# Two heads of an attention unit at partitions 0 and 64, and a new order of matmuls in a step

## What was changed

In the first attention `qs` and `ks` lose their second plane and their rows of zeros. Head 0 lies at partitions 0 to 31 with its maxima at row 32, and head 1 at partitions 64 to 95 with its maxima at row 96. Row matmuls contract over 32 rows and key matmuls over 33. Its loads are split per head, and the eight memsets that zeroed the buffers are gone. The second attention keeps its layout. In both, a step now goes rows, keys, rows, values, and then the same again; the list of row items alternates the heads, and the head that a pair of keys begins with is the other one than that of the row item ahead of it.

```diff
-WIDE = [m for m in ROWS if m[3] == CH]
-SLIM = [m for m in ROWS if m[3] < CH]
+WIDE = [m for two in zip(*[[m for m in ROWS if m[3] == CH and m[0] == a] for a in range(2)]) for m in two]
+SLIM = [m for two in zip(*[[m for m in ROWS if m[3] < CH and m[0] == a] for a in (1, 0)]) for m in two]
 ROWS = [m for two in zip(WIDE, SLIM) for m in two]
...
-    KR = 3 * HD
-    LOADS = 7 if exact else 3
+    KR = 3 * HD if exact else HD
+    LOADS = 7 if exact else 5
+    WIDTH = 2 if exact else 1
...
-        qs = [a_.sb(f"qs{u}", [P, 2, SEQ], DT) for u in range(SLOTS)]
-        ks = [a_.sb(f"ks{u}", [P, 2, SEQ], DT) for u in range(SLOTS)]
+        qs = [a_.sb(f"qs{u}", [P, WIDTH, SEQ], DT) for u in range(SLOTS)]
+        ks = [a_.sb(f"ks{u}", [P, WIDTH, SEQ], DT) for u in range(SLOTS)]
...
+        def head(a, rows):
+            return (slice(0, rows), a) if exact else (slice(2 * HD * a, 2 * HD * a + rows), 0)
+
+        def row_of(a):
+            return (slice(KR, KR + 1), a) if exact else (slice(2 * HD * a + KR, 2 * HD * a + KR + 1), 0)
...
+                    else:
+                        for a in range(2):
+                            for dst, first in ((qs[u], 0), (ks[u], D)):
+                                sp.dma_start(dst[2 * HD * a:2 * HD * a + HD, 0, :],
+                                             QK[0, bass.ds(first + row0 + a * HD, HD), bass.ds(b0, SEQ)]
+                                             ).then_inc(s_ld[u], 16)
...
-                if not exact:
-                    for u in range(SLOTS):
-                        sp.wait_ge(s_zero[u], 2)
...
-                    last = nc.tensor.matmul(pS[:, slot, 0:w], qs[u][0:KR, a, i * P:(i + 1) * P],
-                                            ks[u][0:KR, a, half * CH:half * CH + w],
+                    rows, at = head(a, KR)
+                    last = nc.tensor.matmul(pS[:, slot, 0:w], qs[u][rows, at, i * P:(i + 1) * P],
+                                            ks[u][rows, at, half * CH:half * CH + w],
...
-                    for a in range(2):
-                        last = nc.tensor.matmul(pA[:, n % 2, a, 0:w], ks[u][0:KR + 1, a, j * P:(j + 1) * P],
-                                                qs[u][0:KR + 1, a, q0:q0 + w], start=True, stop=True)
+                    for a in (lead, 1 - lead):
+                        rows, at = head(a, KR + 1)
+                        last = nc.tensor.matmul(pA[:, n % 2, a, 0:w], ks[u][rows, at, j * P:(j + 1) * P],
+                                                qs[u][rows, at, q0:q0 + w], start=True, stop=True)
...
+                def next_keys(r, u, n, more, lead):
+                    if n < NKEY:
+                        keys(r, u, n, lead)
+                    elif more >= 1:
+                        keys(*unit(r, u, 1), n - NKEY, lead)
+
                 def step(r, u, more):
 
                     for n in range(0, NKEY, 2):
                         items = [i for i in rows_at(n) if i[0] <= more]
-                        if n == NKEY // 2 and more >= 1:
-                            turn_maxima(*unit(r, u, 1))
+                        turn = n == NKEY // 2 and more >= 1
                         for i in range(2):
-                            for by, idx in items[i:i + 1]:
+                            lead = 1 - ROWS[rows_at(n)[2 * i][1]][0]
+                            if turn and i == 0:
+                                next_keys(r, u, n + 2, more, lead)
+                                turn_maxima(*unit(r, u, 1))
+                            for by, idx in items[2 * i:2 * i + 1]:
                                 row_item(*unit(r, u, by), idx)
-                            if n + 2 < NKEY:
-                                keys(r, u, n + 2 + i)
-                            elif more >= 1:
-                                keys(*unit(r, u, 1), n + 2 + i - NKEY)
-                        for by, idx in items[2:]:
-                            row_item(*unit(r, u, by), idx)
-                        times_v(r, u, n)
-                        times_v(r, u, n + 1)
+                            if not (turn and i == 0):
+                                next_keys(r, u, n + 2 + i, more, lead)
+                            for by, idx in items[2 * i + 1:2 * i + 2]:
+                                row_item(*unit(r, u, by), idx)
+                            times_v(r, u, n + i)
...
-                if not exact:
-                    for u in range(SLOTS):
-                        for buf in (qs[u], ks[u]):
-                            nc.vector.memset(buf[:, :, :], 0.0).then_inc(s_zero[u], 1)
```

More of the change, by code:

```diff
@@ L531, in attend_pairs @@
         s_init = a_.sem("init")
-        s_zero = [a_.sem(f"zero{u}") for u in range(SLOTS)]
         s_sm = a_.sem("sums")
@@ L560, in load @@
                     row0, b0 = (g % PER_BATCH) * (2 * HD), (g // PER_BATCH) * SEQ
[L561 to L565, removed]
+                    if exact:
+                        for p, row, kp in [(0, 0, 0), (0, HD, 1), (1, 2 * HD, 0)]:
+                            for dst, part, first in ((qs[u], p, 0), (ks[u], kp, D)):
+                                sp.dma_start(dst[row:row + HD, :, :],
+                                             QK[part, bass.ds(first + row0, 2 * HD), bass.ds(b0, SEQ)]
+                                             .rearrange("(a d) n -> d a n", a=2)).then_inc(s_ld[u], 16)
+                    else:
[4 more added lines that the diff above has]
+                                             ).then_inc(s_ld[u], 16)
                     sp.dma_start(vt[u][:, :, :],
@@ L573, in put_maxima @@
                     for a in range(2):
-                        sp.dma_start(qs[u][KR:KR + 1, a, :],
+                        rows, at = row_of(a)
+                        sp.dma_start(qs[u][rows, at, :],
                                      mT[QT * a:QT * (a + 1), u % 2, :]).then_inc(s_row[u], 16)
@@ L638, in _ @@
                 for u in range(SLOTS):
-                    if not exact:
-                        pool.wait_ge(s_zero[u], 2)
-                    pool.wait_ge(s_init, 1 + u)
-                    nc.gpsimd.memset(ks[u][KR:KR + 1, :, :], MS).then_inc(s_init, 1)
+                    for a in range(2):
+                        rows, at = row_of(a)
+                        pool.wait_ge(s_init, 1 + 2 * u + a)
+                        nc.gpsimd.memset(ks[u][rows, at, :], MS).then_inc(s_init, 1)
                 pool.sem_inc(s_rs, 16)
@@ L688, in turn_maxima, with keys @@
                     nc.tensor.transpose(pS[0:2 * QT, (u * USES + NROW) % 2, 0:P], mm_[:, :], identf[:, :]).then_inc(s_s, 1)
-                def keys(r, u, n):
+                def keys(r, u, n, lead=0):
                     c, j, q0, w, first, final = KEYS[n]
@@ L738, in _ @@
                     row_item(0, 1, idx)
-                pe.wait_ge(s_init, 1 + SLOTS)
+                pe.wait_ge(s_init, 1 + 2 * SLOTS)
                 keys(0, 0, 0)
```

## What the kernel has to compute

```python
# first attention, bfloat16
coef = jnp.einsum('bhqd,bhkd->bhqk', q_h, k_h) / scale
coef = jnp.where(causal[None, None], coef, -inf)
attn = jax.nn.softmax(coef, axis=-1)
att_h = jnp.einsum('bhqk,bhkd->bhqd', attn, v_h)
...
# second attention, float32 (its names for q and k are swapped)
scores = jnp.einsum('bsnh,btnh->bnst', k, q) / math.sqrt(HEAD_SIZE)
scores = jnp.triu(scores) + -10000.0 * jnp.tril(ones, k=-1)
attn = jax.nn.softmax(scores, axis=2)
out = jnp.einsum('bnkq,bknh->bqnh', attn, v)
```

## The kernel as it stood

| | |
|---|---|
| median of 3 runs | 3377.35 us (3374.3 to 3382.55) |
| the profiled execution | 3379.56 us, span 3377.9 us |
| busy over the span | PE 84%, DVE 60%, ACT 43%, POOL 27% |
| first attention | from about 189 us to about 740 us |
| second attention | from about 1775 us to about 2340 us |
| PE on `pS`, `pA`, `pO`, both attentions | L675 490.0 us, L679 230.7 us, L697 373.5 us, L711 384.8 us |
| DVE, row maxima (L792) | 788.7 us |
| ACT, exponentials (L757) | 580.4 us |

### One profiled run, no edit

The page is one execution under the profiler, slowest core; times in us unless marked ns, Lnnn a source line. Parts: engine busy times, 40 slices in busy tenths (PEclk is TensorE's granted clock), DMA queues, the critical chain, the costliest instruction groups (busy, mean ns, idle before and its releaser), DMA issues. The chain is left out here.

```text
span 3377.9 us, 52319 instructions
## 1 busy us (share of the span) xinstructions
PE 2824.1 (84%) x16767; PEld 1300.7 (39%) x16808; DVE 2027.9 (60%) x4130; ACT 1446.2 (43%) x2105; POOL 922.7 (27%) x1108
## 2 busy tenths in 40 slices
PE   4768888858999999299979999998554899999898
PEld 2323333324444444144423333332222345665333
DVE  5658888844544443334256666664655576776786
ACT  3526666642222231143325555555455215765232
POOL 2421212212333332143411111111454002221762
PEclk8869999989999999599979999999777899999899
DMA  4221111220112100323233322322874205987642
GB/s 141 80 58 46 42 49 41 49 73 26 41 53 57 38 13 13 152 76 113 93 88 69 74 64 70 73 64 58 229 233 167 109 38 184 325 301 254 219 138 100
DMA packets 236779, 347.21 MB, mean 103 GB/s; under 512 B 97512, under 2 KB 131944, under 8 KB 228049
## 3 DMA queue, kind: packets, MB, share of 16 engines
q1 hardware_dynamic: 220256, 307.60, 29.3%
q0 software_dynamic: 15360, 30.26, 3.0%
q10 hardware_dynamic: 1008, 7.34, 0.6%
HBM read 242.78 MB, written 122.16 MB: 108 GB/s over the span
## 5 line engine op out<-in xcount | busy, mean ns | idle before, releaser
L792 DVE TENSOR_REDUCE b_mx<-b_pS 128x1 f32<-128x512 f32 (+3 forms) x1536 | 788.7, 553 | 275.5 <-PE b_pS L675 206.4
L757 ACT ACTIVATE b_pt<-b_pA 128x1024 bf16<-128x1024 f32 (+7 forms) x768 | 580.4, 808 | 528.9 <-PE b_pA L697 522.5
L675 PE MATMUL b_pS<-b_ks,b_qs 96*128 96x512 bf16 (+7 forms) x1536 | 490.0, 342 | 112.2 <-DVE b_mx L792 64.4
L654 POOL TENSOR_SCALAR_AFFINE_SELECT b_pt<-b_pt 128x256 bf16<-128x256 bf16 (+1 forms) x512 | 202.8, 408 | 966.3 <-ACT b_pt L757 966.1
L711 PE MATMUL b_pO<-b_pt,b_vt 128*33 128x512 f32 (+7 forms) x2304 | 384.8, 441 | 0.2
L697 PE MATMUL b_pA<-b_qs,b_ks 97*128 97x512 f16 (+7 forms) x1536 | 373.5, 329 | 3.6 <-ACT b_pt L757 3.5
L2195 PE MATMUL m_pG<-m_xT,we 128*128 128x512 f16 x1536 | 344.9, 381 | 7.9 <-DMA m_xT<-xnt 7.9
L1283 PE MATMUL d_pG<-d_xT,Wg 128*128 128x512 bf16 x1382 | 310.3, 381 | 23.0 <-DVE d_xT L1445 21.3
L675 PEld LDWEIGHTS b_pS<-b_ks,b_qs 96*128 96x128 bf16 (+1 forms) x1536 | 148.7, 97 | 460.4 <-DVE b_mx L792 338.9
L1295 PE MATMUL d_pY<-Wd,d_hT 128*128 128x512 f16 x1056 | 232.8, 379 | 5.1 <-POOL d_hT L1376 5.1
L679 PE MATMUL b_pS<-identb,mask_qk 128*128 128x128 bf16 x1024 | 230.7, 226 | 0.0
(11 more groups left out here) (283 smaller groups left out, 3869.7 us busy)
## 6 DMA issues: line engine op xcount, KB each, us to landing
qk<-a_qk SPq DMA_DIRECT2D x24, 1024.0 KB, 4.1
b_qs<-qk SPq DMA_DIRECT2D x128, 128.0 KB, 2.7
b_ks<-qk SPq DMA_DIRECT2D x128, 128.0 KB, 3.0
ot<-b_ot SPq DMA_DIRECT2D x128, 128.0 KB
m_ws<-in_L_ffn_Wg SPq DMA_DIRECT2D x64, 256.0 KB, 4.4
m_ws<-in_L_ffn_Wu SPq DMA_DIRECT2D x64, 256.0 KB, 4.6
m_ws<-in_L_ffn_Wd SPq DMA_DIRECT2D x64, 256.0 KB, 5.6
yb<-m_ye SPq DMA_DIRECT2D x64, 256.0 KB, 3.8
```

The costliest lines, as they stand in the source:

```text
L654: nc.gpsimd.affine_select(out=diag, in_=diag, compare_op=ALU.is_ge, fill=0.0, base=0, pattern=[[0, 2], [1, P]], channel_multiplier=-1).the ...
L675: last = nc.tensor.matmul(pS[:, slot, 0:w], qs[u][0:KR, a, i * P:(i + 1) * P], ks[u][0:KR, a, half * CH:half * CH + w], start=True, stop=n ...
L757: nc.scalar.activation(pt[:, n % RINGP, :, 0:w], pA[:, n % 2, :, 0:w], ACT.Exp, scale=scale).then_inc(s_exp, 1)
L792: nc.vector.tensor_reduce(mx[:, half, a, i:i + 1], pS[:, (u * USES + idx) % 2, 0:w], AX.X, ALU.max).then_inc(s_mx, 1)
```

## On the chip

Run time went up by 8.1%.

The changed kernel took 3648.98 us (median of 4 runs, 3647.36 to 3659.22) against 3378.61 us before: a ratio of 1.0809, 95% interval 1.0795 to 1.0823. It is 8% slower.

What follows compares the result with a forecast made beforehand. First attention bound by PE and DVE waiting for each other, second by PE alone; 3377 - 8 (memsets) - 30 (first attention) + 20 (second) = 3359 us, range 3310 to 3408.

Steps and rivals of the forecast that it cites:

- the full clock: First attention: PE busy 412 of 480 us and DVE 385, both taken at full clock, with matmuls reckoned at 2.4 GHz.
- Keys side by side: First attention: paired key matmuls may run on different array rows, freeing up to 1.9 us of PE in about 16 a unit.
- the even order: PE's work spread evenly between reductions: part of 30 us gained in the first attention; at most 16 us back in the second.
- Changes of row count: Rival: every change drains the array, some four a half step at 0.1 us, about 3400 us; slower overall got 0.28.
- The memsets: Start of the first attention: eight memsets of 0.91 us that the first loads wait for go, about 8 us gained.
- The second attention: Values entered twice as often: 0.2 us for 6 more groups in 32 units, 38 us, less at most 16; net plus 20.

## Review

### Why the prediction was wrong

**The main cause, which it missed: the clock.** This is the step that failed: the prediction took the full clock that the first attention had before (1.00) as given, without a reason, and worked out every gain at 2.4 GHz. The change cut the contraction in that stage from 96 and 97 rows, two thirds of them zeros, to 32 and 33. With that the granted clock was 0.50 from the start of the stage to its end, and the stage went from 534.9 to 797.8 us, 262.9 of the 267.9 us by which the profiled span grew. Changing the number of rows alone in the kernel before, with heads, pairing and order as they were, gave 0.50 as well and 3743 us against 3380. With 63 and 64 rows in that kernel it was 0.50 and 3694 us. With the new order alone, at 96 rows, the clock was 1.00 and the kernel took 3387 us, and with the new layout alone 3612 us at 0.50. Begun at full clock, behind a hundred matmuls over all 128 rows, the changed kernel fell back to 0.50 some 6 us after they ended; in those 6 us TensorE had waited 0.64 us for ScalarE, and it was busy 5.00 us of 5.00 around the fall.

The Trainium skill, "TensorE: Matmul & The Clock Gate", section "What's actually happening", says that the default state is throttled and that "activity releases the throttle". The rise from 0.50 to 1.00 under the hundred added matmuls agrees with it. But a TensorE that the profile shows busy for 200 us of 200 stayed at 1.2 GHz here, so in this kernel the busy share does not tell whether the throttle is released, and the measurement decides.

What the chip counts is not settled. Rows in use per matmul is what separated the runs: 96 and 97 went with 1.00, and 63, 64, 32 and 33 with 0.50. Yet with 64 rows and keys side by side, where all 128 rows are in use for part of the time, it was 0.50 too. Another thing came with the few rows in every run: the 0.11 us lost at the changes between rows, keys and masks, which 96, 97 and 128 rows don't have. No run has few rows without these gaps, or the gaps with 96 rows, so the two are not told apart; the new order at 96 rows, which doubled the groups of values and so the changes to and from them, still reached 1.00. Nor was any count between 64 and 96 rows tried.

**Keys side by side: right as a mechanism, and worth far less than forecast.** The prediction said that two key matmuls on different rows of the array could run at the same time, as the values did on different columns. They do: a pair of 512 columns occupied TensorE for 0.54 us at 1.2 GHz with the change behind it, where one after another they would need 0.85. The prediction put the first attention at 30 us gained from this and the even order. Nothing of that came, and by an estimate it would not have come at the full clock either: the new stage has 20,480 columns a unit of two heads, 17.1 us of its 24.4 at 1.2 GHz, which leaves 7.3 us for changes. At 2.4 GHz the columns would be 8.5 us, and the changes, whose 0.11 us was the same at either clock, stay 7.3, together 15.8 us a unit against 15.3 before.

**Changes of row count: named as the rival, and right in size.** The prediction's strongest case for slower was about 0.1 us at each change of row count, some four in half a step. The measured 0.11 us and five or six changes bear it out. Its reading that every change of row count costs was too wide: between 96, 97 and 128 rows nothing is lost, as in the kernel before, where a mask over 128 rows begins 0.11 us after a row matmul over 96 whose 256 columns need 0.11. It priced that case at 3400 us, since it too counted at the full clock. The Trainium skill, "TensorEngine Tiling (Array Packing)", section "Key Properties", says that changing the tiling mode, the way in which the array is divided, drains TensorE; the trace agrees, with its 0.11 us. With 63 and 64 rows in place of 32 and 33, row matmuls and key matmuls of different heads ran side by side with no such gap, and the changed kernel went from 3649 to 3551 us, still at the low clock.

**The memsets: right.** About 8 us were to go from the start of the first attention. From the stage's first memset to its first reduction 9.7 us went (15.2 to 5.5).

**The second attention: right in direction, the term too large.** The prediction charged 0.2 us for each of 6 more groups of values a unit, 38 us, gave back at most 16 us of waits for VectorE, and expected plus 20. It was plus 6.8 us (609.0 to 615.8), the same to 0.1 us in each of the four kernels with the new order. What was mis-sized most is the wait given back. It was read from the idle time that the profile puts before the row matmuls, and that time leaves out the modelled tail of the matmul before. In the kernel before, in the second attention:

```profile
2107.97 0.28 PE L697 MATMUL b_pA<-b_qs,b_ks 97*128 97x128 f16 x2
2108.61 0.50 PE L675 MATMUL b_pS<-b_ks,b_qs 96*128 96x512 f16 x2 [0.37 <-DVE b_mx L792]
```

The two key matmuls need 0.11 us of array time and the row matmul begins 0.64 us after them. TensorE's array lost 0.53 us there, and the row says 0.37. Summed from start to start over ten units (195.3 us before, 197.3 after), rows and keys took 93.7 us before and 80.0 after, while values took 85.1 and 92.7 and masks, which now stand ahead of more values, 15.4 and 23.3. So 60 more groups of values cost 15.5 us, 0.26 each and somewhat more than the 0.2 charged, and the even order gave back 13.7 us. For 32 units that is some 50 us paid and 44 given back, where the prediction had 38 and 16.

**The chance.** Slower was given 0.28, and the range ended at 3408 us, 241 us below what was measured. All terms for the first attention but the memsets had the clock in common, so one wrong premise outweighed them all.

### What to carry to other kernels

Before cutting the rows that a matmul contracts over, or removing padding of zeros, ask whether the stage will keep its clock: here the zeros took no time, and without them every column of the stage took twice as long. Read the granted clock of the stage first in a comparison, and don't take it over from the kernel before when the change alters what the array is given. Matmuls on different rows of the array ran side by side with 33 and 33 rows and with 63 and 64, and were not seen to with 32 and 33, so look in a trace at the counts that you pair. Count 0.11 us for a change between 32, 33, 63 or 64 and 128 rows, and none for one between 96, 97 and 128.

### What the runs showed of the hardware

- TensorE stayed at 1.2 GHz through the first attention of the changed kernel while the profile had it busy 744.3 of 745 us (240 to 985 us). Begun at 2.4 GHz, it fell to 1.2 some 6 us after matmuls over 128 rows gave way to ones over 32 and 33 with masks and values between; in those 6 us it had one wait of 0.64 us.
- The same matmuls over 96 rows, 64 of them zeros, went from 1.2 to 2.4 GHz in that stage (near 245 us before, near 269 with the new order alone) and stayed there.
- A change between 32, 33 and 128 rows, or between 128 and 33 columns of weights, cost about 0.11 us at 1.2 GHz (0.54 us for 512 columns) and at 2.4 GHz (0.32 us). A change between 96, 97 and 128 rows cost nothing (0.11 us for 256 columns at 2.4 GHz).
- A matmul over 63 rows and one over 64 rows of the other head, from partitions 0 and 64, started in the same 10 ns (452.43 us).
